# A decoder layer on one core: a new order from the end of attention to the experts, a new end of the program, and three loads issued by ACT

**Trace summary.** One profiled execution on the slowest core, in us unless ns is written; L12 is line 12 of the kernel. 1 busy time (PEld: TensorE's weight loads), 2 busy tenths in 40 slices (PEclk: granted clock), 3 DMA queues, 4 the chain that ended last, 5 costly groups with the idle time before them and its releaser, 6 DMA issues.

```text
span 302.1 us, 7383 instructions
## 1 busy us (share of the span) xinstructions
PE 259.5 (86%) x2786; PEld 183.8 (61%) x2786; DVE 182.2 (60%) x481; ACT 123.3 (41%) x271; POOL 129.4 (43%) x188
## 2 busy tenths in 40 slices
PE   3799998977999999978965988999999999983930
PEld 3554477865888878867432575666666566553720
DVE  1699358656889999955374331555544777750690
ACT  2412259676564777754251204333333333300031
POOL 8900003581002148753477000555555555552690
PEclk9999999999999999996995899999999999998695
DMA  7999998800000012395122034445544443103951
GB/s 221 334 342 348 346 193 121 208 1 2 4 4 2 2 38 91 83 370 162 37 89 105 17 89 101 123 134 143 149 124 124 135 139 106 44 2 127 350 168 53
DMA packets 37410, 39.56 MB, mean 131 GB/s; under 512 B 5075, under 2 KB 35199, under 8 KB 37376
## 3 DMA queue, kind: packets, MB, share of 16 engines
q1 hardware_dynamic: 33536, 30.66, 37.4%
q0 software_dynamic: 3840, 8.43, 7.8%
HBM read 27.49 MB, written 13.68 MB: 136 GB/s over the span
## 4 chain that ended last, share of the span: by engine, by line
PE 41%; DVE 8%; issue 3%; DMA 2%; ACT 2%; POOL 1%; POOLq 0%; SPq 0%; DVEq 0%
PE psum L801 15%; PE psum L819 6%; PE psum L733 5%; PE psum L783 4%; PE psum L753 2%; PE psum L849 2%; PE psum L811 2%; DMA big<-routed_rows 1%; DVE res L1167 1%; PE psum L614 1%; PE psum L588 1%; DMA routed_rows<-region_w,dest 1%; PE psum L605 1%; DVE stats L1173 1%; PE psum L694 1%
## 5 line engine op out<-in xcount | busy, mean ns | idle before, releaser
L1468 POOL DMA_INDIRECT routed_rows<-region_w,dest x48 | 47.5, 990 | 60.2 <-DVE region_w L1136 52.9
L801 PE MATMUL psum<-big,region_o 128*64 x192 | 46.6, 385 | 0.6 <-ACT region_o L1327 0.6
L1435 POOL DMA_INDIRECT sorted_rows<-region_v,row_i x32 | 31.8, 992 | 10.2 <-issue 7.4
L1327 ACT ACTIVATE region_o<-psum,nw 128x256 f32<-128x256 f32 x48 | 20.0, 471 | 34.5 <-PE psum L783 34.5
L1124 DVE TENSOR_TENSOR region_w<-psum,region_w 128x256 f32<-128x256 f32 x24 | 10.2, 425 | 39.1 <-ACT region_w L1332 39.1
L801 PEld LDWEIGHTS psum<-big,region_o 128*64 128x64 f32 x192 | 24.3, 136 | 15.0 <-issue 4.6
L803 PE MATMUL psum<-big,region_o 128*64 128x256 f32 x128 | 31.0, 385 | 0.0
L819 PE MATMUL psum<-big,region_o 128*64 x96 | 24.9, 382 | 1.1 <-DVE region_o L1127 1.0
L1181 ACT ACTIVATE region_w<-psum 128x512 f32<-128x512 f32 x35 | 19.2, 594 | 16.1 <-PE psum L694 13.3
L1030 DVE TENSOR_REDUCE negmax<-psum 128x16 f32<-128x1024 f32 x16 | 19.6, 1222 | 8.6 <-PE psum L684 8.5
L1213 ACT ACTIVATE res<-res,shift,scales 128x256 f32<-128x256 f32 x24 | 13.7, 594 | 24.8 <-DVE shift L954 24.8
(11 more groups left out here) (210 smaller groups left out, 590.8 us busy)
## 6 DMA issues: line engine op xcount, KB each, us to landing
big<-in_L_ffn_w_dram SPq DMA_DIRECT2D x3, 2560.0 KB, 20.1
region_q<-sorted_rows SPq DMA_DIRECT2D x64, 64.5 KB
big<-routed_rows SPq DMA_DIRECT2D x8, 512.0 KB, 7.2
big<-in_L_ffn_w_dram SPq DMA_DIRECT2D x3, 768.0 KB
sorted_rows<-fill SPq DMA_DIRECT2D x1, 2064.0 KB, 29.6
region_q<-sorted_rows SPq DMA_DIRECT2D x16, 129.0 KB
big<-in_L_ffn_w_dram SPq DMA_DIRECT2D x3, 512.0 KB
res<-in_x_dram SPq DMA_DIRECT2D x2, 512.0 KB, 4.7
```

The costliest lines, as they stand in the source:

```text
L801: mm(gu[0:HT, n * GU:(n + 1) * GU], xT_b[:, c, n * P:n * P + HT], big[:, c * GU:][:, bass.ds(at[n], GU)], start=(c == 0), stop=(c == KC - ...
L1327: ins = a.activation(xe_T[b % 2][:, c, :], bank[b % 2][:, c * 2 * P:(c + 1) * 2 * P], ACT.Copy, scale=nw[:, c:c + 1])
L1435: g.indirect_dma_start(sorted_rows[:, :], bass.IndirectOffsetOnAxis(ap=row_i[:, t, k:k + 1], axis=0), send[:, t, k, :], None).then_inc(sor ...
L1468: g.indirect_dma_start(routed_rows[:, :], bass.IndirectOffsetOnAxis(ap=dest[:, slot, n:n + 1], axis=0), y_e[slot][:, n, :], None, bounds_c ...
```

**Old kernel.**

- time, median of two runs: 301.64 us (301.49 and 301.80)
- the profiled execution: its own time, its span: 303.85 us, 302.1 us
- mean granted clock of TensorE, in parts of 2.4 GHz: 0.948
- busy: PE, DVE, POOL, ACT: 259.5, 182.2, 129.4, 123.3 us

**Reference program.**

```
x = layernorm(x + linear_attention(x))            # cumsum over the 64 positions
x = layernorm(x + cross_attention(x, ctx) + bout) # 32 heads, axial rope, softmax over 64 rows
h = rmsnorm(x) * norm_w
scores = softmax(h @ router_w.T)                  # 32 experts
w, ids = top_k(scores, 4);  w = w / sum(w)
# the 4096 (token, expert) pairs are sorted by expert
g, u = split(ragged_dot(xs, w1)); ys = ragged_dot(silu(g) * u, w2)
routed = sum over the 4 of ys * w
shared = (silu(h @ sg) * (h @ su)) @ sd
x = layernorm(x + x + routed + shared)            # the FFN keeps its own residual
```

**Change tried.** The change writes the tail in another order on every engine, with other banks, and touches four more places.

*Tail.* At step 15 ACT takes the exponential ahead of copying out the probabilities before, and the last transposed probabilities go to banks 2 and 3 and to another place on chip (`turned_home`). On PE `ranked(4)` and `projected(5)` come earlier, `turned(5)` and `turned(6)` stand together, and `shared_down(0)` stands ahead of `tables()`. On DVE `shared_mul(0)` and `shared_mul(1)` stand ahead of the table chain and the other two right behind it. On ACT `gate_shared(0)`, with its table load, stands ahead of `ranks_out(6)`.

```diff
+        turned_home = lambda u: probs_T[u % 2] if u < KC * (B - 1) else probs[(B - 2) % 2][:, 512 * (u % 2):512 * (u % 2) + 512]
...
-            group(("T", u), "A", 4 + u % 2)
+            group(("T", u), "A", 2 + u % 2)
...
-            sp.wait_ge(bank_full, FULL[("S", B - 1)])
-            load_experts(EARLY, KEPT, ld_late)
-            sp.wait_ge(bank_full, FULL[("inv", TT - 1)])
+            parts = (("S", B - 1), ("T", KC * B - 1), ("O", TT - 1))
+            for n, key in enumerate(parts):
+                sp.wait_ge(bank_full, FULL[key])
+                load_experts(EARLY + (KEPT - EARLY) * n // len(parts), EARLY + (KEPT - EARLY) * (n + 1) // len(parts), ld_late)
+            sp.wait_ge(bank_full, FULL[("u", 0)])
             load_experts(FREED, E, ld_late)
...
+                if b < BY_ACT:
+                    return
...
-            values(B - 2)
             turned_probs(B - 1)
             spread_inverse(6)
-            values(B - 1)
+            values(B - 2)
             ranked(3)
             turned(4)
-            spread_inverse(7)
+            values(B - 1)
             scored(4)
             projected(5)
+            spread_inverse(7)
+            ranked(4)
             projected(6)
...
-            shared_up(0, ("g",))
-            ranked(4)
-            shared_up(0, ("u",))
-            turned(5)
+            shared_up(0)
+            turned(5), turned(6)
             shared_up(1, ("g",))
-            scored(5)
-            turned(6)
+            scored(5), scored(6)
             shared_up(1, ("u",))
-            scored(6)
             ranked(5)
             shared_up(2, ("g",))
             ranked(6)
             tile_counts()
-            shared_up(2, ("u",)), shared_up(3)
+            shared_up(3, ("g",))
+            shared_up(2, ("u",)), shared_up(3, ("u",))
+            shared_down(0)
             tables()
-            for i in range(PR):
+            for i in range(1, PR):
                 shared_down(i)
...
-            keep_busy(bank[2], 40)
+            keep_busy(bank[2], 55)
...
-                for k in range(2):
-                    ins = mm(bank[t % 2][:, 0:D], ident[:, :], y4[t][:, k, :], start=(k == 0), stop=(k == 1))
+                for k in range(3):
+                    ins = mm(bank[t % 2][:, 0:D], ident[:, :], y4[t][:, k, :], start=(k == 0), stop=(k == 2))
...
-                for t in PIECES[i]:
-                    normalise(t, send[:, t, 0, 0:D], gain).then_inc(h_ready, 1)
+                if i > 0:
+                    for t in PIECES[i]:
+                        normalise(t, send[:, t, 0, 0:D], gain).then_inc(h_ready, 1)
...
+                if i == 0:
+                    ins.then_inc(onehot_ready, 1)
+                    return
+                link(ins)
...
             norm_h(4)
+            sum_weights(3), place_rows(3)
             inverse(7)
-            sum_weights(3), place_rows(3)
+            route(4)
             divided(7)
-            route(4)
             add_y(5)
             sum_weights(4), place_rows(4)
             add_y(6)
-            norm_h(5)
-            norm_h(6)
-            route(5)
+            norm_h(5), norm_h(6)
+            route(5), route(6)
             sum_weights(5), place_rows(5)
-            route(6)
             sum_weights(6), place_rows(6)
...
+            shared_mul(0), shared_mul(1)
...
-            shared_mul(0), shared_mul(1)
+            shared_mul(2), shared_mul(3)
...
-            shared_mul(2), shared_mul(3)
...
                     dve.wait_ge(sum_ready, t + 1)
+                    dve.wait_ge(late_sum_ready, t + 1)
                     v.tensor_tensor(res[:, t, :], res[:, t, :], bank[t % 2][:, 0:D], ALU.add).then_inc(sum_read, 1)
                 if 1 <= t <= TT:
                     dve.wait_ge(final_stats, t)
                     v.bn_aggr(mv[:, t - 1, :], stats[:, t - 1, :]).then_inc(final_mv, 1)
                 if t < TT:
                     dve.wait_ge(sum_read, t + 1)
-                    dve.wait_ge(late_sum_ready, t + 1)
-                    v.tensor_tensor(res[:, t, :], res[:, t, :], y4[t][:, 2, :], ALU.add).then_inc(y_used, 1)
+                    v.bn_stats(stats[:, t, :], res[:, t, :]).then_inc(final_stats, 1)
+                if 1 <= t <= TT:
+                    dve.wait_ge(final_mv, t)
+                    v.tensor_scalar(ve[:, 0, t - 1:t], mv[:, t - 1:t, 1], LN_EPS, None, ALU.add).then_inc(final_ve, 1)
                 if t >= 2:
                     dve.wait_ge(final_rstd, t - 1)
                     shift_of(slice(t - 2, t - 1), final_shift)
-                if t < TT:
-                    dve.wait_ge(y_used, t + 1)
-                    v.bn_stats(stats[:, t, :], res[:, t, :]).then_inc(final_stats, 1)
...
-                if s >= T_LAG:
+                if T_LAG <= s < B - 1:
...
+            probs_out(B - 2), probs_out(B - 1)
             weigh(3)
-            o_out(7)
+            copies(4)
             ranks_out(3)
             h_out(4)
-            copies(4)
+            o_out(7)
             logits_out(4)
-            x2(3)
             weigh(4)
+            ranks_out(4)
             copies(5)
-            ranks_out(4)
-            x2(4)
-            h_out(5)
+            x2(3), x2(4)
+            h_out(5), h_out(6)
             copies(6)
-            logits_out(5)
-            h_out(6)
+            logits_out(5), logits_out(6)
             copies(7)
             weigh(5)
-            logits_out(6)
             ranks_out(5)
             weigh(6)
+            gate_shared(0)
             ranks_out(6)
-            for n in range(4):
+            for n in range(1, 4):
                 gate_shared(n)
             x2(5), x2(6)
+            act.wait_ge(sorted_written, 16 * TT * TOP)
+            for b in range(BY_ACT):
+                act.dma_start(rows_in[b][HT:P, :, :], first_rows[:, 2 * b:2 * b + 2, :]).then_inc(row_in[b], 16)
...
-            factors(0), factors(1)
+            tiles, n = tiles_of_piece(0), len(PIECES[0])
+            gains(0)
+            pool.wait_ge(rstd_ready, PR + 1)
+            pool.wait_ge(bank_full, SEND_FREE[0])
+            for t in PIECES[0]:
+                g.tensor_scalar(send[:, t, 0, 0:D], res[:, t, :], mv[:, t, 0:1], gain[:, t:t + 1], ALU.subtract, ALU.mult)\
+                    .then_inc(h_ready, 1)
+            number_rows(0)
+            pool.wait_ge(onehot_ready, 1)
+            link(g.tensor_tensor(picked[:, tiles, 0:2], onehot[:, tiles, 0:2], onehot[:, tiles, 2:4], ALU.add))
+            g.tensor_tensor(chosen[:, tiles, :], picked[:, tiles, 0], picked[:, tiles, 1], ALU.add).then_inc(chosen_ready, 1)
+            factors(1)
             send_rows(0, 0, 4)
             factors(2)
             send_rows(0, 4, 8), send_rows(1, 0, 2)
             factors(3)
-            send_rows(1, 2, 4), send_rows(2, 0, 3)
+            send_rows(1, 2, 4), send_rows(2, 0, 2)
             factors(4)
-            send_rows(2, 3, 4), send_rows(3, 0, 2)
+            send_rows(2, 2, 4), send_rows(3, 0, 3)
             factors(5)
-            send_rows(3, 2, 3)
+            send_rows(3, 3, 4)
             factors(6)
-            send_rows(3, 3, 4)
             for i in (4, 5, 6):
                 send_rows(i, 0, 4)
...
-            with pool.Fori(0, ROUNDS) as r:
+            with pool.Fori(0, ROUNDS - 1) as r:
                 for slot in range(SLOTS):
                     send_back(r * SLOTS + slot, slot)
-
+            for slot in range(SLOTS):
+                send_back((ROUNDS - 1) * SLOTS + slot, slot)
+
+            pool.wait_ge(*READ[("sd", PR - 1)])
             for t in range(TT + 2):
                 if t < TT:
                     pool.wait_ge(ld_y[t], 16)
-                    g.tensor_tensor(y4[t][:, 2, :], y4[t][:, 2, :], y4[t][:, 3, :], ALU.add).then_inc(late_sum_ready, 1)
+                    g.tensor_tensor(res[:, t, :], res[:, t, :], y4[t][:, 3, :], ALU.add).then_inc(late_sum_ready, 1)
                 if t >= 2:
-                    inverse_std(0, final_mv, t - 1, at=t - 2).then_inc(final_rstd, 1)
+                    pool.wait_ge(final_ve, t - 1)
+                    g.tensor_tensor(rstd[:, t - 2:t - 1], ve[:, 0, t - 2:t - 1], neghalf[:, 0:1], ALU.pow).then_inc(final_rstd, 1)
```

77 lines of the change are left out of this document (38 added, 39 removed).

**After the run.** The edit saved 4.9% of the run time.

| | before | after |
|---|---|---|
| time, median of the runs (us) | 301.64 | 286.73 (286.31 and 287.14) |
| ratio after / before, 95% interval | | 0.9505 (0.9443 to 0.9568) |
| profiled execution: span, own time (us) | 302.1, 303.85 | 284.6, 286.31 |
| profiled execution: mean granted clock | 0.948 | 0.99 |

The account below looks back on a forecast made before the run. Tail bound by TensorE: 33.8 us of own work plus 15.5 us of holes (8.95) and low clock (6.5). Tail 15.9 and end 0.2 make 16.1 us off 301.64: 285.5 us, range 283.5 to 290.6.

Parts of the forecast that it names:

- The tail: From attention's end to the first expert block's transposes: gapless TensorE work of 33.8 us, transposes at 165.7, 15.9 us earlier.
- both holes: TensorE waits in the tail: 1.55 us inside ranked(3) without a releaser, 5.74 us before u2; both expected to go.
- T28's share of it: Start of TensorE's tail, brought forward 0.45 us by GpSimd taking over VectorE work in the loop; range -0.5 to 0.65.
- the first hole: The 1.55 us inside ranked(3), called an accident; its return was part of a rival at 290.5 us.
- The sends: GpSimd's sends of sorted rows: last end at 158.6, release 159.8, first block on chip 162.8, with 2.9 us to spare.
- ACT's three loads are worth nothing: First blocks' loads moved from SP to ACT: the 0.65 us saved per block on SP lies under PE.
- The end: Final sums of routed rows: TensorE sums three of four rows, last normalisation at 295.3, 0.2 us earlier.
- So I take it that it falls again.: Clock falls in TensorE's 2.8 us idle gap before the final sums; ten matmuls then take 7.19 us.
- The rival's price: Clock holds at the end, with what written-out sends may give: 1.5 us less, 284.0 us; chance 0.20.
- The last line of arithmetic: Whole kernel: the 16.1 us difference taken off the median of 301.64 us gives 285.5 us.
- No hole was left: Rival in the tail: a 1.55 us hole returns with 3.4 us for low clock, 290.5 us; chance 0.18.
- the sends did not end last: Rival at the first block: late ranks make TensorE wait for sorted rows, losing 2.8 us, 288.3 us; chance 0.08.

Follow-up runs that it names:

- experiment 12: Changed kernel with the first piece's normalisation and the sum of its one-hot rows back on VectorE: median 287.14 us, ratio 0.948.
- experiment 4: Changed kernel with expert weights issued as before, EARLY to KEPT in one go behind S15, the rest behind the last inverse: median 291.67 us, ratio 0.958.
- experiment 5: Kernel before with one edit, the expert weights from EARLY to KEPT issued in three parts instead of one go: median 298.66 us, ratio 0.985.
- experiment 6: Changed kernel with the weights from EARLY to KEPT in one go, but issued later, behind y5: median 286.19 us, ratio 0.944.
- experiment 11: Changed kernel with ACT's three fixed loads of the first blocks back on SyncE's queue: median 287.21 us, ratio 0.948.
- experiments 7: Changed kernel with the whole old end: 40 fills, two routed rows summed by TensorE, VectorE's second addition, looped sends: median 287.87 us, ratio 0.950.
- experiment 9: Changed kernel with the old end again, but keeping 55 fills: median 287.81 us, ratio 0.950.
- Experiments 7 to 9: The middle one, number 8, is the changed kernel with 40 instead of 55 fills ahead of the final sums: median 287.43 us, ratio 0.947.
- experiment 1: Kernel before with one edit, shared_mul(0) and shared_mul(1) ahead of VectorE's table chain: median 300.76 us, ratio 0.991.
- experiment 3: Changed kernel with a hole made by hand, TensorE also waiting for a small load ahead of values(14): median 288.54 us, ratio 0.951.
- experiments 2: Changed kernel with shared_mul(0) and shared_mul(1) put back behind VectorE's table chain: median 291.72 us, ratio 0.962.

**Why the prediction came out, and which steps did not.**

**The tail: held.** Forecast 15.9 us, measured 15.84; both holes and both low stretches went, and TensorE's own work is 33.8 us as summed from the earlier trace rows. T28's share of it, 0.45, is 0.54 (experiment 12). The chain on VectorE was to have 1.2 us to spare and has 0.4: place_rows(6) waited 1.32 us because ACT's table load and gate_shared(0) now stand ahead of ranks_out(6), as the prediction had allowed. turned(5) and turned(6) cost nothing.

**What the first hole was: half held.** I took it for gone because the weights come in smaller parts. Experiments 4 and 5 show that it comes and goes with this edit in both kernels. The Trainium skill (Runtime: NRT & Kernel Launch, Instruction fetch mechanics) says that a next block of code is fetched while the current one runs, at mostly hidden cost. By that rule the hole would be an accident; the runs show no accident, 1.55, 1.73 and 2.66 us with the load in one go beside short matmuls and none with it in parts. Everything in the traces points to a wait for instructions: a packet of the instruction queue came some 3 us late in all three executions with the hole and in none without, the stop is at the same matmul by number, and TensorE goes on 1.4 to 1.6 us after the packet's end (experiment 6). It is not proved: no view names a releaser or says whose instructions q8 carries, and no edit moved the packet alone. Experiment 6 shows the same load without a hole where TensorE takes few instructions. That both must meet, the load and the short matmuls, fits every run here but was not tried by itself.

**The sends: the step missed, without effect on the time.** The last send ended at 159.2 (forecast 158.6), but ACT and SP were released at 160.8 and not 159.8, and the first rows took longer to land than an output row: issued from 160.8, they keep the DMA engines at 0.91 and 0.85 in the two us from 163, and the last of the first block's landed at 165.3, not 162.8. Instead of 2.9 us there was 0.7 us to spare. "ACT's three loads are worth nothing" looked at the first block alone; experiment 11 shows the second block late without them, in one execution.

**The end: the step that failed.** "So I take it that it falls again." In the profiled execution the clock held in the 2.8 us gap. The rival's price of 1.5 us on top of my 0.2, 1.7 in all, stands against a measured 2.05. Nor is "holds" a property of the kernel: of the eight profiled executions with 55 fills (gaps of 2.55 to 3.03 us) the clock fell in five.

The second fault does not hang on the clock. The prediction laid the end out on TensorE, where the last sum sets the end in either kernel, and gave VectorE's dropped addition no price. VectorE's reading of the last sum, before and after:

```profile
292.74 0.40 DVE L1160 TENSOR_TENSOR res<-res,psum 128x256 f32<-128x256 f32 x1
...
275.62 0.42 DVE L1168 TENSOR_TENSOR res<-res,psum 128x256 f32<-128x256 f32 x1 [0.46 <-PE psum L853]
```

Before, TensorE had ended that sum at 289.88 + 1.10 = 290.98, after waiting for its rows, and VectorE came to it 1.76 us later; now it is there at once (275.58). With the old end these readings follow each other by some 1.71 us from the fourth tile on (before, and experiments 7 and 9), without a wait on VectorE, while rows come every 1.55 us (experiment 9), so VectorE falls behind. GpSimd, too, works there without a wait, and the change takes a small addition from it as well as one from VectorE; which of the two engines set the pace, no run separates. Experiments 7 to 9 show 0.7 us for the clock alone, 0.7 for the changed work alone and 0.55 that only both give, from one execution each. The written-out sends gave nothing, as said: the last one starts 2.80 us behind the first fill before, 2.81 after.

**The last line of arithmetic.** I took the difference of two spans off the median of before, but the profiled execution of before was itself 2.2 us above that median (303.85 against 301.64). From its own time, the forecast would have been 287.75; with the end's 2.05 us, 285.9, against 286.31 of the profiled execution after. The two misses, 1.85 us at the end and 2.2 here, went against each other: 285.5 stands closer to 286.73 than its steps deserve.

**The rivals.** No hole was left, the sends did not end last, nothing slowed; the clock held at the end, in the profiled execution. Whether the hole is left is decided by one edit of the diff (experiment 4).

**What to carry to other kernels.**

A reader that frees a bank belongs ahead of a long chain on its in-order engine only if its own input is ready there too: moved alone, it took 2.8 of 15.8 us (experiment 1). Where TensorE stands still without a releaser while DMA engines are at 1.0 beside it, move or split that load first: it is the cheapest edit of this diff, and worth a third of it. Price a hole as its length plus a stretch at half clock that may or may not come, and take differences between stages from a fixed event in the program, not from the start of the span, and off the time of the execution that the spans are from.

**What the runs showed of the hardware.**

- **Whether a hole lowers the clock from 1.00 to 0.50 (2.4 to 1.2 GHz) is not decided by its length alone between 1.5 and 3 us.** It held behind 1.23 (experiment 3), 2.37 (2) and three of the eight gaps of 2.55 to 3.03 us at the end; it fell behind 1.55, 1.73 and 2.79 (1), 1.99 (11), 2.66 (4) and the other five gaps; it fell in all five executions with a gap of 4.3 to 4.5 us. The Trainium skill (TensorE: Matmul & The Clock Gate, Part 1: The HAM clock gate) says that the window in which the gate watches TensorE runs free of the kernel, so that one kernel has a different number of slow matmuls from run to run. These rows agree, as do the times of experiment 2.
- GpSimd's normalisation of a tile takes 1.2 us where its addition of equal size takes 0.72:

```profile
96.01 2.45 POOL L1461 TENSOR_SCALAR region_v<-res,mv,scales 128x256 f32<-128x256 f32 x2
```

- VectorE's addition of two 128x256 tiles in SBUF takes 0.42 us, and 0.89 us where it starts while an addition of GpSimd runs. From the kernel before:

```profile
289.65 0.72 POOL L1477 TENSOR_TENSOR big<-big 128x256 f32<-128x256 f32 x1
289.77 0.89 DVE L1167 TENSOR_TENSOR res<-res,big 128x256 f32<-128x256 f32 x1
...
293.18 0.42 DVE L1167 TENSOR_TENSOR res<-res,big 128x256 f32<-128x256 f32 x1
```

  The group's mean of 0.66 us in experiment 7 mixes the two; in experiment 9 seven of the eight take 0.42 or 0.43. With one operand in PSUM the addition takes 0.42 us beside GpSimd's too (changed kernel, 266.64, beside GpSimd's from 266.56).
